# The context's value projection moved from the self-attention loop to between the first layer's products

## The diff under test

The sixteen half tiles of the value projection (`value_half`) no longer stand in the loop: two follow the first sub-layer, three and three stand between the products of the second, three follow the third's dense products, and five its cluster selection. The value weights are loaded and split in the first sub-layer, the key weights late, after the last half tile. The loop keeps the key halves. The context's tiles are loaded and split a second time, on buffers of their own, since the loop still needs them. The scaling of the column sums (`column_term`) goes from DVE to ACT, and the row terms of the first two tiles stand before the second pair's quantisation on DVE. Buffers and PSUM banks are laid out anew: the values use banks 6 and 7.

```diff
-        WV_CHUNKS = ((0, 1), (2,), (3,), ())
+        WK_CHUNKS = ((0, 1), (2,), (3,), ())
+        V_AFTER_LN0 = (0, 1)
+        V_AFTER_XAT = ((), (2, 3, 4), (), (5, 6, 7))
+        V_AFTER_FFN = (8, 9, 10)
+        V_AFTER_CLUSTERS = (11, 12, 13, 14, 15)
...
+            ctile = ctxT.rearrange("(c p) n -> p c n", p=P)
+            sp.dma_start(cvr[0], ctile[:, :, 0:P]).then_inc(d_cv[0], 16)
+            sp.dma_start(wvraw[:], wvT.rearrange("(c p) n -> p c n", p=P)).then_inc(d_wv, 16)
+            sp.dma_start(cvr[1], ctile[:, :, P:2 * P]).then_inc(d_cv[1], 16)
             sp.dma_start(wfraw[:], wfT.rearrange("(c p) n -> p c n", p=P)).then_inc(d_wf, 16)
             sp.dma_start(cenraw[:], centT.rearrange("(c p) n -> p c n", p=P)).then_inc(d_cen, 16)
             sp.dma_start(asgi[:], asg.partition_broadcast(NCL)).then_inc(d_asg, 16)
             sp.dma_start(fb[:], fbias.partition_broadcast(P)).then_inc(d_fb, 16)
+            sp.wait_ge(gemm_done, T)
...
+            for i in range(2, CT):
+                sp.wait_ge(v_done, 2 * i - 2)
+                sp.dma_start(cvr[i % 2], ctile[:, :, i * P:(i + 1) * P]).then_inc(d_cv[i % 2], 16)
+                if i == 4:
+                    sp.wait_ge(xat_done, T)
+                    sp.wait_ge(xb_used, T)
+                    sp.dma_start(bab[:], ba.partition_broadcast(P)).then_inc(d_ba, 16)
+                    sp.dma_start(ctr[0], ctile[:, :, 0:P]).then_inc(d_ctl[0], 16)
+                    sp.dma_start(nwt, nw).then_inc(d_nw, 16)
+            sp.wait_ge(v_done, 2 * CT)
             sp.dma_start(wkraw[:], wkT.rearrange("(c p) n -> p c n", p=P)).then_inc(d_wk, 16)
...
+            wv_low(0)
+            ln_power(0)
+            ln_power(1)
+            wv_low(1)
+            value_context_low(0)
+            wv_low(2)
+            wv_low(3)
+            residual(0)
+            residual(1)
+            ln_power(2)
+            ln_power(3)
+            value_context_low(1)
+            residual(2)
+            residual(3)
+            low(1, wfl[:, 0, :], wfraw[:, 0, :], wfh[:, 0, :])
+            low(1, wfl[:, 1, :], wfraw[:, 1, :], wfh[:, 1, :])
+            value_context_low(2)
+            ln_power(T)
+            ln_power(T + 1)
+            low(1, wfl[:, 2, :], wfraw[:, 2, :], wfh[:, 2, :])
+            low(1, wfl[:, 3, :], wfraw[:, 3, :], wfh[:, 3, :])
+            low(2, cenl[:], cenraw[:], cenh[:])
+            value_context_low(3)
+            ln_power(T + 2)
+            ln_power(T + 3)
+            value_context_low(4)
+            for n in range(6):
+                wa_low(n)
+            value_context_low(5)
             for n in range(6, 3 * C):
                 wa_low(n)
-            context_low(0, 0)
-            for c in range(C):
+            value_context_low(6)
+            value_context_low(7)
+            for t in range(T):
+                ln_power(2 * T + t)
+
+            def wk_low(c):
                 pool.wait_ge(wk_high, c + 1)
                 pool.tensor_tensor(wkl[:, c, :], wkraw[:, c, :], wkh[:, c, :].bitcast(F32), ALU.subtract)\
                     .then_inc(wk_split, 1)
-            for t in range(T):
-                ln_power(2 * T + t)
-
-            def values_weights_low(c):
-                pool.wait_ge(wv_high, c + 1)
-                pool.tensor_tensor(wvl[:, c, :], wvraw[:, c, :], wvh[:, c, :].bitcast(F32), ALU.subtract)\
-                    .then_inc(wv_split, 1)
 
             for t in range(T):
                 part = v3[:, t * H1 * 3 * D1:(t + 1) * H1 * 3 * D1].rearrange("p (h k d) -> p h k d", k=3, d=D1)
                 pool.wait_ge(v_mid, t + 1)
                 pool.tensor_tensor(part[:, :, 2, :], yb[:, 1, :].rearrange("p (h d) -> p h d", d=D1),
                                    part[:, :, 1, :], ALU.subtract).then_inc(v_low, 1)
-                for c in WV_CHUNKS[t]:
-                    values_weights_low(c)
+                for c in WK_CHUNKS[t]:
+                    wk_low(c)
+            context_low(0, 0)
...
+            def value_context_high(i):
+                act.wait_ge(d_cv[i % 2], 16 * (i // 2 + 1))
+                if i >= 2:
+                    act.wait_ge(v_done, 2 * i - 2)
+                act.activation(cvh[i % 2], cvr[i % 2], ACT.Copy).then_inc(cv_high, 1)
+
+            def values_out(n):
+                act.wait_ge(v_done, n + 1)
+                act.activation(vf[:, n // 2, n % 2 * D:(n % 2 + 1) * D], bank[7 - n % 2][:], ACT.Copy).then_inc(v_out, 1)
+
+            def column_term(b):
+
+                act.wait_ge(r2_psum, b + 1)
+                act.activation(bbn[:, b, :], bank[b][:], ACT.Copy, scale=scal[:, 9:10]).then_inc(bbn_ready, 1)
...
+            act.wait_ge(d_wv, 16)
+            act.activation(wvh[:, 0, :], wvraw[:, 0, :], ACT.Copy).then_inc(wv_high, 1)
+            value_context_high(0)
+            for c in range(1, C):
+                act.activation(wvh[:, c, :], wvraw[:, c, :], ACT.Copy).then_inc(wv_high, 1)
+            column_term(0)
+            column_term(1)
+            value_context_high(1)
             high(d_wf, wfh[:], wfraw[:])
             high(d_cen, cenh[:], cenraw[:])
-            def wa_high_part(c):
-                act.activation(wah[:, c, :], waraw[:, c, :], ACT.Copy).then_inc(wa_high, 1)
-
-            act.wait_ge(d_wa, 16)
-            wa_high_part(0)
-            for t in range(T):
+            for n in V_AFTER_LN0:
+                values_out(n)
+            def rows_codes(t):
                 act.wait_ge(c1_psum, t + 1)
                 act.activation(c1t[:, t % 2, :], bank16[t % 2][:, 0:D], ACT.Copy).then_inc(c1t_ready, 1)
-                if t in (1, 2):
-                    wa_high_part(t)
-                if t >= 1:
-                    act.wait_ge(rowb_ready, t)
-                    if t >= 3:
-                        act.wait_ge(ln_done, T + t - 2)
-                    act.activation(yb[:, (t - 1) % 2, :], bank[2 + t - 1][:], ACT.Identity,
-                                   bias=stat[:, t - 1, 11:12], scale=scal[:, 6:7]).then_inc(u_ready, 1)
-            wa_high_part(3)
-            act.wait_ge(rowb_ready, T)
-            act.wait_ge(ln_done, T + 2)
-            act.activation(yb[:, (T - 1) % 2, :], bank[2 + T - 1][:], ACT.Identity,
-                           bias=stat[:, T - 1, 11:12], scale=scal[:, 6:7]).then_inc(u_ready, 1)
+
+            def dequantised(t):
+                act.wait_ge(rowb_ready, t + 1)
+                if t >= 2:
+                    act.wait_ge(ln_done, T + t - 1)
+                act.activation(yb[:, t % 2, :], bank[2 + t][:], ACT.Identity,
+                               bias=stat[:, t, 11:12], scale=scal[:, 6:7]).then_inc(u_ready, 1)
+
+            rows_codes(0)
+            rows_codes(1)
+            value_context_high(2)
+            dequantised(0)
+            dequantised(1)
+            values_out(2)
+            values_out(3)
+            value_context_high(3)
+            values_out(4)
+            rows_codes(2)
+            rows_codes(3)
+            dequantised(2)
+            values_out(5)
+            value_context_high(4)
+            dequantised(3)
+            values_out(6)
+            values_out(7)
+            value_context_high(5)
...
+            def row_term(t):
+
+                dve.wait_ge(xat_done, t + 1)
+                dve.tensor_scalar(stat[:, t, 11:12], bank[t % 2][:, 496 + 2 * t:497 + 2 * t], scal[:, 10:11],
+                                  scal[:, 11:12], ALU.mult, ALU.add).then_inc(rowb_ready, 1)
...
+                    row_term(0)
+                    row_term(1)
                 quantise(pair)
...
+            def value_half(n):
+
+                i, h = n // 2, n % 2
+                cols = slice(h * D, (h + 1) * D)
+                pe.wait_ge(cv_split, i + 1)
+                if n >= 2:
+                    pe.wait_ge(v_out, n - 1)
+                for c in range(C):
+                    if n == 0:
+                        pe.wait_ge(wv_split, c + 1)
+                    ins = product(bank[7 - n % 2][:], cvh[i % 2][:, c, :], cvl[i % 2][:, c, :], wvh[:, c, cols],
+                                  wvl[:, c, cols], c == 0, c == C - 1)
+                ins.then_inc(v_done, 1)
+
+            pe.wait_ge(xt_ready, T)
             for b in range(B):
                 pe.wait_ge(c2_ready, b + 1)
                 for c in range(C):
-                    ins = pe.matmul(bank[7 - b][:], oneb[:], c2[:, b * C + c, :], start=c == 0, stop=c == C - 1)
+                    ins = pe.matmul(bank[b][:], oneb[:], c2[:, b * C + c, :], start=c == 0, stop=c == C - 1)
                 ins.then_inc(r2_psum, 1)
+            for n in V_AFTER_LN0:
+                value_half(n)
 
             def transpose_c1(t):
                 pe.wait_ge(c1_ready, t + 1)
                 if t >= 2:
                     pe.wait_ge(c1t_ready, t - 1)
                 else:
-                    pe.wait_ge(xt_ready, T)
+                    pe.wait_ge(bbn_ready, t + 1)
                 for c in range(C):
```

(203 more changed lines are left out.)

12 lines of the change are left out of this document (removed).

## The computation

```python
x = _layernorm(x + _L0_attn_ref(x, ...))         # product with a block-masked weight
x = _layernorm(x + _L0_xattn_ref(x, ctx, ...))   # fake-quantised x times fake-quantised ctx
x = _layernorm(x + _L0_ffn_ref(x, ...))          # dense layer, rows and clusters selected
x = _layernorm(x + _L1_attn_ref(x, ...))         # self-attention, 32 heads of 16
x = _layernorm(x + _L1_xattn_ref(x, ctx, ...))   # cross-attention, 8 key/value heads of 128
x = _layernorm(x + _L1_ffn_ref(x, ...))
# in _L1_xattn_ref, and independent of x:
k = rmsnorm(ctx @ k_proj_w.T)                    # 1024 x 512 times 512 x 1024
v = ctx @ v_proj_w.T                             # the same shape, no norm
```

## Baseline

| | before |
|---|---|
| median of three runs | 853.7 us (851.34 to 854.18) |
| span of the profiled execution | 851.6 us |
| PE, PEld busy | 767.3 us (90%), 629.6 us (74%) |
| DVE, ACT, POOL busy | 647.7 us (76%), 466.6 us (55%), 344.7 us (40%) |
| chain that ended last | PE 70%, DVE 14%, issue 5%, ACT 4%, POOL 1% |

### Its profile

The page is one execution under the profiler, slowest core; times in us unless marked ns, Lnnn a source line. Parts: engine busy times, 40 slices in busy tenths (PEclk is TensorE's granted clock), DMA queues, the critical chain, the costliest instruction groups (busy, mean ns, idle before and its releaser), DMA issues.

```text
span 851.6 us, 14978 instructions
## 1 busy us (share of the span) xinstructions
PE 767.3 (90%) x4637; PEld 629.6 (74%) x4639; DVE 647.7 (76%) x1662; ACT 466.6 (55%) x1065; POOL 344.7 (40%) x329
## 2 busy tenths in 40 slices
PE   4639598999999997779999999999999999999876
PEld 3428386777777775657888888888888888888765
DVE  5985732888888886676897877978879788788665
ACT  2333042777677675246656666666566665766410
POOL 1558154554455543343343414433244333422231
PEclk9858697999999998898999999999999999999988
DMA  8601110000000012101111011110111101020001
GB/s 310 225 26 73 48 63 0 13 15 2 12 12 12 12 50 88 31 18 50 51 51 50 1 49 49 49 49 0 49 49 49 29 20 49 0 99 27 13 1 50
DMA packets 21828, 39.36 MB, mean 46 GB/s; under 512 B 1760, under 2 KB 6368, under 8 KB 21792
## 3 DMA queue, kind: packets, MB, share of 16 engines
q1 hardware_dynamic: 21792, 38.91, 13.3%
HBM read 37.86 MB, written 1.05 MB: 46 GB/s over the span
## 4 chain that ended last, share of the span: by engine, by line
PE 70%; DVE 14%; issue 5%; ACT 4%; POOL 1%; DVEq 0%; POOLq 0%; ACTq 0%
PE bank L1536 19%; PE bank L1538 17%; PE bank L1537 17%; PE bank L1834 6%; PE bank L1662 2%; PE bank L1672 2%; DVE ptl L1376 2%; PE bank L1702 2%; ACT wqh L858 1%; PE bank L1805 1%; PE bank L1687 1%; PE bank L1703 1%; PE bank L1728 1%; ACT px L896 1%; DVE px L1361 1%
## 5 line engine op out<-in xcount | busy, mean ns | idle before, releaser
L896 ACT ACTIVATE px<-px,small 128x512 f32<-128x512 f32 x128 | 91.5, 717 | 122.0 <-DVE small L1361 122.0
L1376 DVE TENSOR_TENSOR ptl<-bank,pth 128x512 fp32r<-128x512 f32 x128 | 82.3, 684 | 8.1 <-ACT pth L902 7.0
L608 POOL TENSOR_TENSOR wol<-stg,woh 128x512 fp32r<-128x512 f32 x32 | 40.5, 1299 | 117.9 <-ACT woh L864 117.9
L1361 DVE CUSTOM_DVE_ANT_0 px<-bank,mk 128x512 f32<-128x512 f32 x128 | 82.8, 683 | 0.9 <-PE bank L1538 0.9
L623 POOL TENSOR_TENSOR small<-small,half 128x4 f32<-128x4 f32 x32 | 36.1, 1129 | 110.8 <-DVE small L1341 110.7
L1536 PE MATMUL bank<-ptl,vh 128*128 128x256 f32 x256 | 74.8, 292 | 3.5 <-issue 1.9
L785 ACT ACTIVATE rowp<-rowp,nrm 128x128 f32<-128x128 f32 (+1 forms) x128 | 57.3, 448 | 31.9 <-DVE nrm L1262 31.8
L1834 PE MATMUL bank<-cst,px 128*128 128x128 f32 x512 | 70.3, 278 | 2.3 <-DVE px L1370 2.2
L1537 PE MATMUL bank<-pth,vl 128*128 128x256 f32 x256 | 72.2, 282 | 0.0
L1538 PE MATMUL bank<-pth,vh 128*128 128x256 f32 x256 | 72.2, 282 | 0.0
L902 ACT ACTIVATE pth<-bank 128x512 fp32r<-128x512 f32 x128 | 69.4, 597 | 2.3 <-PE bank L1834 1.4
(11 more groups left out here) (274 smaller groups left out, 2282.0 us busy)
## 6 DMA issues: line engine op xcount, KB each, us to landing
stg<-in_wqT SPq DMA_DIRECT2D x8, 1024.0 KB, 5.5
stg<-in_woT SPq DMA_DIRECT2D x8, 1024.0 KB, 5.1
waraw<-in_waT SPq DMA_DIRECT2D x1, 3072.0 KB, 15.5
ctxn<-in_ctx SPq DMA_DIRECT2D x2, 1024.0 KB, 14.2
ctr<-in_ctxT SPq DMA_DIRECT2D x8, 256.0 KB, 2.6
wkraw<-in_wkT SPq DMA_DIRECT2D x1, 2048.0 KB, 7.7
wvraw<-in_wvT SPq DMA_DIRECT2D x1, 2048.0 KB, 7.8
m<-in_m0T SPq DMA_DIRECT2D x1, 1024.0 KB, 5.5
```

The costliest lines, as they stand in the source:

```text
L608: pool.tensor_tensor(wol[:, j, :], stg[:, j, :], woh[:, j, :].bitcast(F32), ALU.subtract)\
L896: act.activation(px[k][:], px[k][:], ACT.Exp, scale=-1.0, bias=xmx[:, k:k + 1], accum_out=xz[:, k:k + 1]).then_inc(s_exp, 1)
L1361: dve.tensor_tensor_reduce(px[k][:], bank[at_bank + q][:], mk[:, q, :], -1.0, 3e38, ALU.add, ALU.min, xmx[:, k:k + 1]).then_inc(s_max, 1)
L1376: dve.tensor_tensor(ptl[:, :, cols], bank[2 + q][:].rearrange("p (k q) -> p k q", q=P), pth[:, :, cols].bitcast(F32), ALU.subtract).then_i ...
```

## Expected

PE was taken to pace the self-attention loop, with DVE the next limit at once. From 853.7 us, the loop gives back 14 and the front adds 18: about 857 us, range 838 to 873 us.

## On the chip

New time over old: 1.054, so slower.

The kernel after the change takes 898.9 us (895.1 to 901.1) against 852.5 us of the kernel before beside it: a ratio of 1.054, with an interval of 1.052 to 1.056. It is 46.4 us slower. The spans of the two profiled executions differ by 897.1 - 851.6 = 45.5 us.

A forecast was written before the change was run, and what follows sets the result against it.

The forecast's parts named there:

- the loop's gain: Self-attention loop: with 24 value products fewer, passes shrink from 23.6 to about 21.8 us; eight give back some 14 us.
- the waits for PE: Self-attention loop: DVE's waits for PE are small, 6.1 us in six passes for the sums of the outputs.
- The front's term: Front: sixteen half tiles cost PE 41 us at full clock, much fits idle time; the front grows by some 18 us.
- The strongest way to the other side: Halves fall almost wholly into idle time, front grows 8 us, passes shrink to 20.2 us; near 835 us; faster: chance 0.40.

## Afterwards

### Why the prediction was wrong

The prediction said: passes of the self-attention's loop shrink from 23.6 to 21.8 us and give back 14 us, the front grows by 18 us, and the kernel ends at 857 us, within 838 to 873. It ended at 898.9 us.

**The step that failed is the loop's gain.** It was computed at the full clock: less work on PE, so DVE sets the pace. The sign was wrong. Without the 24 value products PE has nothing to do while it waits in program order for DVE (1.91 us in the pass that was read), and behind this wait the granted clock falls from 1.00 to 0.50, so that a pass takes 27.2 us at a mean clock of 0.69 instead of 23.6 at 1.00. At half the clock the units that lost their value products (4 to 7) take some 3.0 us each, as before, and the key products of the next two units take 3.5 us longer together. The loop cost 20.0 us instead of giving 14. With the forecast gain, even the front as measured would have ended at 853.7 - 14 + 25.8 = 865.5 us, inside the range. That it is the clock, and not the new buffers and banks, was shown from both sides: the value products left out of the kernel before, with its front, buffers and banks as they were, made it 23.5 us slower (877.4 against 853.9 us), with passes of 27.2 us at 0.69; and 24 idle products for each pass put into the kernel after made it 21 us faster (877.6 us), with passes of 23.6 us at 1.00. The Trainium skill, "TensorE: Matmul & The Clock Gate", section "HAM oscillation — how this bites in real kernels", tells of a loop whose waits for DMA throttle PE anew in each iteration. The trace shows such a fall in each of the long passes, but here PE waits for DVE and not for DMA, and a pass takes 27.2 us instead of 23.6. The profile before could not show this clock, since PE was full there, but it had its warnings: in the front, where PE had gaps, the clock stood at 0.59 and 0.70.

**The size of the gain was wrong too.** Even at the full clock a pass is not 21.8 us long. With 12 idle products for each pass, enough to hold 1.00, passes took 22.8 us on average, and the one pass of the kernel after that ran at 1.00 throughout took 22.5 us. DVE is busy 19.6 us of a pass with the 12 idle products. The prediction put 1.6 us of waits on top of DVE's work, and that is what those for exponentials measured (9.6 us in six passes). It called the waits for PE small and left them out; they stay (4.6 us in six passes), and so do those for DVE's own results (2.5 us), 1.2 us in a pass together. These three with DVE's work make 22.4 of the 22.8 us. Eight passes shorter by 0.8 to 1.1 us are 6 to 9 us, about half of the 14 that were forecast.

**The front's term had the right mechanism and was too small.** Forecast were 18 us, measured 25.8. With the value half tiles cut to a quarter of their products the front was 14.3 us shorter, so that much is PE's own work that found no idle time, ahead of the transposes in PE's order. The prediction saw that, though at 0.21 us for a product where the front of the kernel after shows 0.23. It saw the waits for weights and context tiles on POOL, but not those on ACT: the split of a context tile that is still being loaded stands ahead of work that PE needs, and the load itself, issued right behind three others, took 4.85 us where one of the same size without them took 2.79. With two of these splits moved behind that work the kernel took 889.2 us, 9.7 us less. The two savings were not tried together; they may overlap, and how much of the rest is due to DVE's slower operations beside POOL was not isolated.

**The strongest way to the other side did not come.** It needed halves that fall almost wholly into idle time, with a front only 8 us longer, and passes of 20.2 us; the front grew by 25.8 us, and the shortest pass took 22.5.

The main cause of the 46.4 us: the chain of layer norms in the front grew by 25.8 us, by value products (14.3 us with three quarters of them) and by waits for their operands, which stand in program order ahead of it, and the loop lost 20.0 us because with PE's filling gone the granted clock fell. Even with the clock held by 12 idle products the kernel takes 867.3 us, 1.8% over before: the loop's gain of 6 to 9 us cannot pay for the front.

### What to carry to other kernels

A loop in which PE is busy 99% of the time at the full clock may be paced by PE and yet gain little from less work on it: look first at how long the next engine's own chain is, its waits included, and then at what PE will do in the gaps, since a gap can halve the clock for what follows. Work that is independent of the critical chain is worth its time as filling where an in-order engine would else wait; moved elsewhere, it must be ready before its place in the program order comes, on every engine that splits, copies or loads for it. When a kernel slows although work was taken out, read the granted clock stretch by stretch before anything else.

### What the runs showed of the hardware

Twelve idle products for a pass, half of what had been taken out, were enough to hold the granted clock at 1.00, and the kernel after was 31.6 us faster with them than without, 26.6 us of it in the loop. What decides it exactly is open: in units 4 to 7 of the first pass the kernel after stayed at 1.00 although PE waited 1.19, 0.93, 1.12 and 0.84 us there and was busy only 15.29 of the 20 us around them, and in later passes, with the same products and a wait of 1.9 us at the start of these units, it did not.

```profile
178.00:198.00 20.00, 15.29 (x142) 11.64 (x142) 16.91 (x56) 14.18 (x41) 10.76 (x15) 1.00 0.05 14
```

DVE's operations on single tensors in SBUF were slower beside POOL, in both kernels, and those read here lasted about as long as the POOL instruction beside them. Two rows of DVE with one of POOL from the timelines of before (first fence), and two pairs from after, where POOL split the value weights meanwhile:

```profile
32.00 0.54 DVE L1084 TENSOR_SCALAR c1f<-xr,scal 128x512 f32<-128x512 f32 x1
32.22 1.43 POOL L485 TENSOR_TENSOR xb<-xr,bbn 128x512 f32<-128x512 f32 x1 [1.39 <-DVE bbn L1096]
32.45 1.48 DVE L1084 TENSOR_SCALAR c1f<-xr,scal 128x512 f32<-128x512 f32 x1
```

```profile
30.77 2.34 POOL L489 TENSOR_TENSOR wvl<-wvraw,wvh 128x1024 fp32r<-128x1024 f32 x1
30.93 2.46 DVE L1108 TENSOR_SCALAR xr<-yb,stat 128x512 f32<-128x512 f32 x1
...
34.49 2.54 POOL L489 TENSOR_TENSOR wvl<-wvraw,wvh 128x1024 fp32r<-128x1024 f32 x1
34.73 2.59 DVE L1161 TENSOR_SCALAR c1f<-xr,scal 128x512 f32<-128x512 f32 x1
```

The same scaling of 128x512 took 0.54 us before POOL began, 1.48 beside a POOL instruction of 1.43 us and 2.59 beside one of 2.54 us, and each slowed operation ended 0.3 us behind its POOL instruction. After, two scalings took 3.08 instead of 1.16 us and the next two 4.01 instead of 1.94; the rows put that down to POOL's instructions beside them, which are longer for the value weights (128x1024). The Trainium skill, "GPSIMD Engine Reference", section "1. Specifications", says that GpSimd shares its SBUF interfaces with VectorE and contends with VectorE instructions in a two-port mode or with two inputs in SBUF. The rows agree that the two contend; they do not show the mode, and no run took POOL's work away by itself. Element-wise work on POOL thus also has a price on DVE, here about 4 us more than before in these four operations, which stand in the front's chain of waits; what the front would gain without it was not measured.
